# Local attention on one core: the exponential reads the scores by head with the negated maximum as its bias, and the clamp of the norms moves to GpSimd

**Profile.** How to read it: one execution, slowest core, us unless ns; L and a number is a source line. 1 busy time by engine, 2 the same in 40 slices (tenths; PEclk the granted TensorE clock), 3 DMA queues, 4 the chain that set the end, 5 groups by cost and what they waited for, 6 DMA issues and landing times.

```text
span 1248.7 us, 31056 instructions
## 1 busy us (share of the span) xinstructions
PE 1056.2 (85%) x11136; PEld 772.7 (62%) x11136; DVE 930.5 (75%) x1688; ACT 757.5 (61%) x1347; POOL 608.4 (49%) x440
## 2 busy tenths in 40 slices
PE   1898898898988657888988988989998998998875
PEld 0566566576675545766666666666666666666642
DVE  5355665656556559898898898898898898898821
ACT  1645545556456146677676777777677677678541
POOL 1123233132142256656666666667666666666700
PEclk9699898998988859899999999999999999999995
DMA  2300000000000021000010010110111011011000
GB/s 88 111 4 2 3 2 1 3 0 3 3 0 5 1 86 28 18 21 19 21 26 13 21 26 14 23 27 14 23 27 29 23 26 30 21 26 31 23 9 8
DMA packets 20737, 26.85 MB, mean 22 GB/s; under 512 B 3264, under 2 KB 12864, under 8 KB 20288
## 3 DMA queue, kind: packets, MB, share of 16 engines
q1 hardware_dynamic: 20672, 25.98, 8.2%
HBM read 8.18 MB, written 2.10 MB: 8 GB/s over the span
## 4 chain that ended last, share of the span: by engine, by line
PE 24%; DVE 15%; issue 14%; ACT 9%; POOL 2%; DVEq 1%; ACTq 0%; POOLq 0%
PE f_bank L979 8%; PE f_bank L989 4%; DVE f_by_cos L1410 3%; DVE f_ssq L1419 2%; PE f_bank L1075 2%; PE f_bank L1121 2%; DVE f_top L1458 2%; ACT f_probs L1219 2%; PE f_bank L1099 1%; ACT L1219 1%; ACT L1191 1%; ACT f_V_here L1212 1%; DVE f_by_sin L1414 1%; DVE f_by_sin L1415 1%; DVE f_o_tok L1445 1%
## 5 line engine op out<-in xcount | busy, mean ns | idle before, releaser
L1286 POOL TENSOR_TENSOR f_qk_n<-f_by_cos,f_by_sin 128x512 f32<-128x512 f32 x128 | 163.2, 1276 | 232.0 <-DVE f_by_sin L1415 179.7
L1290 POOL TENSOR_TENSOR f_rnorm<-f_ssq_c,f_half_neg 128x16 f32<-128x16 f32 x64 | 186.6, 2916 | 7.0
L979 PE MATMUL f_bank<-f_wqkv_part,f_hT_part 128*128 128x512 f32 x576 | 151.4, 409 | 25.6 <-DVE f_hT_part L1332 22.8
L572 POOL TENSOR_SCALAR_AFFINE_SELECT m_AG<-m_AG 128x512 f32<-128x512 f32 x128 | 88.8, 713 | 169.1 <-DVE m_AG L727 169.1
L727 DVE TENSOR_TENSOR m_AG<-m_G,m_decay 128x512 f32<-128x512 f32 x128 | 82.1, 682 | 103.7 <-PE m_G L418 98.1
L979 PEld LDWEIGHTS f_bank<-f_wqkv_part,f_hT_part 128*128 128x128 f32 x576 | 106.6, 192 | 56.9 <-issue 26.5
L1410 DVE TENSOR_TENSOR f_by_cos<-f_qk,f_cos_t 128x512 f32<-128x512 f32 x128 | 130.8, 1022 | 12.7 <-ACT f_qk L1204 11.5
L1294 POOL TENSOR_TENSOR f_qk_n<-f_qk_n,f_rnorm 128x1024 f32<-128x1024 f32 x64 | 121.8, 1904 | 6.6
L1204 ACT ACTIVATE f_qk<-f_bank 128x512 f32<-128x512 f32 x128 | 76.0, 594 | 77.5 <-PE f_bank L979 75.7
L979 PE MATMUL f_bank<-f_h2n_part,f_w1s_part 128*128 128x512 f32 (+1 forms) x288 | 94.5, 438 | 22.3 <-ACT f_hid L1191 17.8
L1458 DVE TENSOR_REDUCE f_top<-f_bank 128x4 f32<-128x512 f32 x128 | 87.6, 684 | 28.2 <-PE f_bank L1121 27.7
(11 more groups left out here) (162 smaller groups left out, 2509.5 us busy)
## 6 DMA issues: line engine op xcount, KB each, us to landing
f_V_prev<-f_V_here SPq DMA_DIRECT2D x112, 130.0 KB, 2.3
f_w<-wf SPq DMA_DIRECT2D x2, 1557.0 KB, 6.9
X<-x SPq DMA_DIRECT2D x8, 256.0 KB, 2.9
out<-X SPq DMA_DIRECT2D x8, 256.0 KB, 2.3
m_w_whole<-wm SPq DMA_DIRECT2D x1, 1096.0 KB, 6.6
const<-consts SPq DMA_DIRECT2D x1, 816.0 KB, 4.5
m_of_i<-m_cum_parts SPq DMA_DIRECT2D x48, 8.0 KB
m_of_j<-m_cum_parts SPq DMA_DIRECT2D x48, 8.0 KB
```

The source lines that it names most:

```text
L572: pool.affine_select(ag, ag, pattern=[[0, NT], [1, P]], compare_op=ALU.is_ge, fill=0.0, base=0, channel_multiplier=-1).then_inc(causal_don ...
L979: mm = pe.matmul(out, stationary(a), moving(b), start=(i == 0), stop=(i == 2))
L1286: pool.tensor_tensor(qk_n[:, part], by_cos[:, part], by_sin[:, part], ALU.add).then_inc(rot_done[0], 1)
L1290: pool.tensor_tensor(rnorm[:, :], ssq_c[:, :], half_neg[:, :], ALU.pow).then_inc(rnorm_done[0], 1)
```

**Starting point.**

| what | value |
|---|---|
| median of 3 runs | 1260.27 us (1251.75 to 1260.3) |
| time of the profiled execution | 1250.42 us |
| span of the profiled execution | 1248.7 us |
| mean granted TensorE clock | 0.937 of full speed |
| busy over the span | PE 85%, VectorE (DVE) 75%, ScalarE (ACT) 61%, GpSimd (POOL) 49% |
| share of the chain that ended last | PE 24%, DVE 15%, issue 14%, ACT 9%, POOL 2% |

**Task.**

```python
l2norm = lambda t: t / jnp.clip(jnp.linalg.norm(t, axis=-1, keepdims=True), 1e-12)
q, k = rotary_xpos(l2norm(q) * qs, l2norm(k) * ksc)        # 8 heads of 64
# windows of 64 queries; each looks at 128 keys: its own window and the one before
sim = jnp.einsum('bhwid,bhwjd->bhwij', bq, bk)
sim = jnp.where(mask, -jnp.finfo(sim.dtype).max, sim)
attn = jax.nn.softmax(sim, axis=-1)
out = jnp.einsum('bhwij,bhwjd->bhwid', attn, bv)
x = x + out @ wo                                            # then the gated feed-forward layer
```

**Change tried.** The subtraction of the row maximum on VectorE is gone, with its buffer `less`. One instruction on VectorE negates the eight maxima, and ScalarE's exponential reads each head's 128 scores straight from PSUM with that head's negated maximum as its bias: eight instructions in place of two. The clamp of the sums of squares goes from VectorE to GpSimd, ahead of the power.

```diff
@@ ScalarE, tile u-2
                         for e in range(2):
-                            h = slice(e * 4, e * 4 + 4)
-                            has(act, less_done, b2[0], 2 * b2[1] + e + 1)
+                            has(act, neg_done, b2[0], b2[1] + 1)
                             has(act, pt_full, b2[0], 2 * b2[1] + e - 1)
-                            act.activation(probs[:, h, :], less[:, h, :], ACT.Exp).then_inc(probs_done[0], 1)
+                            for p in range(4):
+                                h = e * 4 + p
+                                ex = act.activation(probs[:, h, :], psS[e][:, p * P:(p + 1) * P], ACT.Exp,
+                                                    bias=neg_top[:, h:h + 1])
+                            ex.then_inc(probs_done[0], 1)
@@ GpSimd
-                        has(pool, ssq_done, G, 3 * u + 3)
+                        has(pool, ssq_done, G, 2 * u + 2)
+                        has(pool, rnorm_done, G, u)
+                        pool.nop(nofuse=True)
+                        pool.tensor_scalar(ssq_c[:, :], ssq[:, :], 1e-24, None, ALU.max).then_inc(clamp_done[0], 1)
                         has(pool, unit_done, G, u)
+                        has(pool, clamp_done, G, u + 1)
                         pool.tensor_tensor(rnorm[:, :], ssq_c[:, :], half_neg[:, :], ALU.pow).then_inc(rnorm_done[0], 1)
@@ VectorE, norms
                         by_tables(0, 2)
-                        G, u = now
-                        has(dve, ssq_done, G, 3 * u + 2)
-                        has(dve, rnorm_done, G, u)
-                        dve.tensor_scalar(ssq_c[:, :], ssq[:, :], 1e-24, None, ALU.max).then_inc(ssq_done[0], 1)
@@ VectorE, scores
                         for e in range(2):
                             h = slice(e * 4, e * 4 + 4)
-                            has(dve, probs_done, G, 2 * u + e - 1)
+                            has(dve, neg_done, G, u)
                             has(dve, sim_full, G, 4 * u + 4)
                             scores = psS[e][:, :].rearrange("p (a b) -> p a b", a=4)
                             dve.tensor_reduce(top[:, h], scores, AX.X, ALU.max).then_inc(top_done[0], 1)
-                            has(dve, top_done, G, 2 * u + e + 1)
-                            dve.tensor_tensor(less[:, h, :], scores, top[:, h].unsqueeze(2).broadcast_to([P, 4, P]),
-                                              ALU.subtract).then_inc(less_done[0], 1)
+                        has(dve, top_done, G, 2 * u + 2)
+                        has(dve, probs_done, G, 2 * u)
+                        dve.tensor_scalar(neg_top[:, :], top[:, :], -1.0, None, ALU.mult).then_inc(neg_done[0], 1)
```

More of the change, by code:

```diff
@@ L786, in layers_phase @@
         V_prev = sb("f_V_prev", [P, NT, HEADS, DH + 1])
-        less = sb("f_less", [P, 8, P])
         ident_b = sb("f_ident_b", [P, P], BF16)
@@ L790, in layers_phase @@
         top = sb("f_top", [P, 8])
+        neg_top = sb("f_neg_top", [P, 8])
         probs = sb("f_probs", [P, 8, P])
@@ L824, in layers_phase @@
         sq_done, qk_done, v_done = counted("sq_done", 8), counted("qk_done", 8), counted("v_done", 4)
-        ssq_done, cos_done, sin_done = counted("ssq_done", 12), counted("cos_done", 8), counted("sin_done", 8)
+        ssq_done, cos_done, sin_done = counted("ssq_done", 8), counted("cos_done", 8), counted("sin_done", 8)
         rnorm_done, rot_done, unit_done = counted("rnorm_done", 4), counted("rot_done", 8), counted("unit_done", 4)
@@ L829, in layers_phase @@
         sim_full = counted("sim_full", 16)
-        top_done, less_done = counted("top_done", 8), counted("less_done", 8)
+        top_done, neg_done, clamp_done = counted("top_done", 8), counted("neg_done", 4), counted("clamp_done", 4)
         probs_done = counted("probs_done", 8)
@@ L852, in layers_phase @@
                     h2_done, h2c_done, h2sq_done, gelu_done],
-            "dve": [hT_rest_done, h2n_rest_done, ssq_done, cos_done, sin_done, top_done, less_done, rden_done,
+            "dve": [hT_rest_done, h2n_rest_done, ssq_done, cos_done, sin_done, top_done, neg_done, rden_done,
                     o_done, x2_done, ve_done, h2n_done, hid_done, y_done, out_done],
-            "pool": [rnorm_done, rot_done, unit_done, rstd_done],
+            "pool": [clamp_done, rnorm_done, rot_done, unit_done, rstd_done],
             "sp": shift_done,
@@ L1204, in take @@
                             act.activation(qk[:, half_of, :], bank[:, :], ACT.Copy).then_inc(qk_done[0], 1)
-                            has(act, ssq_done, G, 3 * u - 1 - half_of)
+                            has(act, ssq_done, G, 2 * u - half_of)
                             act.activation(sq[:, half_of, :], bank[:, :], ACT.Square).then_inc(sq_done[0], 1)
@@ L1417, in by_tables @@
                         has(dve, sq_done, G, 2 * u + n)
-                        has(dve, ssq_done, G, 3 * u)
+                        has(dve, clamp_done, G, u)
                         dve.tensor_reduce(ssq[:, i * HEADS:(i + 1) * HEADS], sq[:, i, :].rearrange("p (h d) -> p h d", d=DH),
```

**Estimate beforehand.** The prediction took VectorE and TensorE to share the limit in the layers phase. From 1260 us it took 65 gained by VectorE's relief and added 37 for the exponentials: about 1232 us, 8 times in 10 between 1198 and 1262.

**Outcome.** The edit cost 4.3% of the run time.

The changed kernel takes 1311.26 us (median of 4 runs, 1307.54 to 1316.53) against 1258.76 us before (4 runs, 1251.75 to 1260.3). The ratio is 1.043, with a 95% interval of 1.037 to 1.049: slower by 52.5 us (4.3%). Its profiled execution took 1307.54 us with a span of 1305.8 us, at a mean granted TensorE clock of 0.928.

The account below looks back on a forecast made before the run.

Parts of the forecast that it names:

- What the exponentials cost: On ScalarE, eight 128x128 exponentials per tile at about 0.29 us each, 2.3 us against 1.16: 1.15 us more.
- How much of it is on the path: ScalarE's exponentials are on the chain in about two tiles of four: 2.3 us times 16, 37 us lost.
- What VectorE's relief is worth: Half of the 8.1 us removed from VectorE per four-tile sequence, 4.1 us, times 16: 65 us gained.
- The gaps on the chain: Per four-tile sequence, 2.8 us: 1.06 and 0.64 us from the clamp, 0.57 from a subtraction, a like gap after the second maximum.
- common limit: In the layers phase VectorE (176.97 of 200 us busy) and TensorE (183.04) share the limit, the chain passing between them.
- What was taken off VectorE: Per tile, two 692 ns subtractions and the 803 ns clamp go, a 0.15 us negation comes: about 2.0 us net.
- GpSimd's room for the clamp: GpSimd takes over the clamp, a few tenths of a us per tile, with idle time beside it.
- The other side: Small exponentials at 0.4 us, ScalarE pacing three tiles of four: 96 us lost against 65, 1291 us; slower by over 1%: 0.15.

**Why the prediction was wrong.**

**Main cause.** Cutting the exponential into eight instructions, each with a maximum from SBUF as its bias, set ScalarE's work per tile from 1.16 to 2.18 us, and most of that lies on the path of the tile. TensorE can't transpose the probabilities before they are there: with its weight loads it waited 90 us for them in the changed kernel, 21 before. The copy of q, which VectorE waits for and GpSimd behind it, stands behind them in ScalarE's queue: VectorE waited 78 us for the copies of q and k, 11 before. With that cut alone put into the old kernel it took 1322.96 us against 1257.32. With the cut alone taken out of the changed kernel (two exponentials of four heads each, with one head's maximum as the bias of all four) it took 1265.26 us. What was won on VectorE hardly counted against it.

**What the exponentials cost, right.** The prediction put one at 0.29 us and eight at 2.3 us; a step of 0.26 us from one to the next and 2.18 us for eight were measured. The Trainium skill, page "ScalarE: Activation LUTs", section "What ACT_TABLE_LOAD costs", gives about 280 ns plus 0.833 ns per element for an instruction with a pointer bias, and an overlap of about 93 ns. As an estimate from that page, one of 128 elements takes 387 ns, with a step of 294 ns. The trace agrees with the first, at 392 ns; its step of 0.26 us, with the scores read from PSUM, is a little shorter, and with the cut alone, reading from SBUF, the step was 0.29 us ((2.44 - 0.395) / 7).

**How much of it is on the path, too low.** The prediction had the exponentials on the chain in two tiles of four, and so counted half of what they add, 37 us. Put alone into the old kernel, the split added 82 us to ScalarE and 65.6 us to the time; put back into the kernel with two wide ones, 58 us (2.18 against 1.27 us per tile) and some 46 us. It is four fifths, not a half. The chain of the old kernel could not show this, because the work added to ScalarE moved ScalarE onto the chain: its share went from 9% to 18%.

**What VectorE's relief is worth, the step that failed most.** The prediction put the work taken off VectorE at a gain of 65 us. It counted 2.8 us of clamp and subtraction on the chain of one sequence, and rounded this up to half of what was removed, because other VectorE work was queued behind. It was worth little or nothing. With the clamp alone moved to GpSimd, the time was 1260.86 against 1257.32 us, within its interval; with the full relief and two wide exponentials 1265.26 us, and 1257.3 against 1257.28 us once the maxima lay in PSUM and the negation no longer waited for GpSimd. VectorE was then busy 153 us in 200 in place of 177. The two wide exponentials took 7 us more of ScalarE than the old ones; at four fifths, that hides some 5 us of gain, an estimate. In the changed kernel itself four fifths of ScalarE's 65 us is 52 us, the whole loss of 52.5, and leaves the relief nothing.

The gaps on the chain were really there. The failed part is that they would turn into time. Behind VectorE stood TensorE, with 183 us of 200 busy in the same window, and GpSimd, whose power and multiplication take 4.8 us in a tile. With VectorE out of the way (2% of the chain in place of 15%) the chain ran through these at the same pace: 46.0 us per sequence against 46.1. A busy share of 88% beside one of 92% was read as a common limit, from which either engine's relief gives back half. No run shortened TensorE's or GpSimd's part, so that this would give time is not shown.

**What was taken off VectorE, mis-sized.** The prediction counted the clamp's 0.8 us as VectorE's work, and so the gaps of 1.06 and 0.64 us on the chain. In every tile of the old kernel the clamp ended just as an instruction of GpSimd did, in 63 of 64 the addition of the rotary parts. With the clamp gone, VectorE's busy time fell by 25.5 us and not by the clamp's 52: the rest of the wait passed to VectorE's other instructions. The negation was put at 0.15 us. Undisturbed it takes 0.17, but its mean was 682 ns and its longest 1.9 us, since it can wait for GpSimd's multiplication to end. It gave back half a microsecond per tile of the relief. Freed of this wait, the changed kernel took 1302.46 us, a difference within the intervals.

**GpSimd's room for the clamp, right.** It took 253 ns there, and moving it changed the time by nothing measurable; that is the sum of what it cost GpSimd and gave VectorE, which no run parts.

**The other side.** The prediction named a way to a loss, with 1291 us: small exponentials of 0.4 us each would cost 96 us against the 65 gained. The direction came true, and the path through ScalarE, but by other terms: the exponentials came at 0.26 us, and the slowdown came because almost nothing stood against them. That way had ScalarE set the pace in three tiles of four, which is near the four fifths measured.

**What to carry to other kernels.**

Before work is taken off an engine that is on the chain, look at the next engines: where another is as busy in the same window, take that engine's chain as the new end and give the relief a worth of zero until something says otherwise. Ask also whether the time of the instruction that goes is work or a wait for another engine: a wait passes to the next instruction. Before an instruction is cut in pieces to save another engine a pass, count the pieces times the step seen on the trace; here four pieces of a quarter each cost nearly twice the whole, on an engine with a quarter of its time idle, and four fifths of that came through. One bias for four heads needs no cut at all, and with it the other half of the same idea was neutral; but it shifts three of the four heads by another head's maximum, which is safe only where a head's scores do not lie far above that one.

**What the runs showed of the hardware.**

A VectorE instruction on SBUF can last as long as what GpSimd is doing. The negation of 128x8 took 170 ns or up to 1908 ns. In the kernel with two wide exponentials, all 29 of the 64 that took over 200 ns ended with GpSimd's multiplication, and 27 of them began with it, within 0.1 us. Reading its eight numbers from PSUM it took 166 to 168 ns in all 64 tiles. The old kernel's clamp of 128x16 took 653 to 1659 ns on VectorE, and ended with a GpSimd instruction in all 64 tiles. The Trainium skill, "GPSIMD Engine Reference", section "1. Specifications", says that GpSimd shares its SBUF interfaces with VectorE, with contention where VectorE's instruction runs in a two-port mode or has two SBUF inputs. The trace agrees that they contend; in which mode the negation and the clamp ran, no row shows.

The delay can pass to the next instruction with SBUF operands: with the negation freed, the subtraction of 128x512 behind it, with two SBUF inputs, went from a median of 678 ns to 2329 ns, and the rotary multiplication of 128x512, also with two, from a mean of 796 to 944 ns. Shortening one such instruction is then no gain where GpSimd works through the whole stretch: the negations gave back 48 us, and VectorE's busy time fell by 4.
